# Moving DMA issues and table building on the SyncE and VectorE queues of a fused transformer block with a mixture of experts

## The chip, the cores and the metric

One core of one Trainium2 chip. The metric is the device time of one execution in microseconds (us). Five engines run programs of their own and meet through semaphores: TensorE (PE), VectorE (DVE), ScalarE (ACT), GpSimd (POOL) and SyncE (SP), whose only work here is to issue DMAs. The execution of the kernel before that was profiled took 850.34 us.

## What is computed

```python
x = L0_attn_x                                    # (8, 512, 128)
x = x + 0.5 * ffn(layernorm(x))                  # expert stage 0
x = x + attn(layernorm(x))                       # 16 heads, ALiBi bias, causal
x = x + 0.5 * ffn(layernorm(x))                  # expert stage 1
# ffn(x):
xn = (x - mu) * rsqrt(var + EPS) * ln_gamma + ln_beta
abel_out = gelu(xn @ abel_w + abel_b)
topw, topi = top_k(xn @ moe_gate_w + moe_gate_b, 2)      # 2 of 8 experts
moe_out = sum over picks of softmax(topw) * (gelu(xn @ ew1 + eb1) @ ew2 + eb2)
for i in range(3): moe_out = moe_out @ expm(gens[i])
gate = sigmoid(concat(abel_out, moe_out) @ gc_w + gc_b)
return x + abel_out * (1 - gate) + moe_out * gate
```

## The kernel before

The 4096 rows are held as 8 chunks (CH) of 512 rows, each 4 tiles of 128. The program has a front, expert stage 0, the attention of 8 batches, and expert stage 1.

**Front.** For each chunk g TensorE projects it (L2137), VectorE picks two experts per row (`gate_logits`, L1567, then `gate_top`) and counts places (`gate_place`), ScalarE takes the Gelu of the abel branch (`abel_bias`, L1096), and GpSimd scatters each row twice into `z_rows`, sorted by expert (L814). Two steps of squaring run beside this for the matrix exponentials (L2049, L2050 on PE, L1489 on DVE). At its end `fold_rotation` multiplies the rotation into the second weights (`w2_rot`, DVE L1495 to L1512) and makes the second bias in three bf16 parts (`b2_parts`, signalled by `bias_parts`).

**Tables.** The rows go to the experts in runs: run 0 is chunks 0 and 1, run 1 chunks 2 to 7, runs 2 and 3 are the same for stage 1 (chunks 0 to 5, and 6 and 7). For each run `count_rows` saves the counts (L1629 to L1632), `make_table` works out which expert and which rows each tile of 128 has (L1645 to L1668), and SyncE's `zero_gaps` fills what is unused behind each expert's rows (8 DMAs of 66 KB, L658, after two reads of the counts into registers, L654). `count_rows` of run r waits for the gaps of run r-1.

**Expert stage.** 80 tiles run in 20 quads (q) of four, or 40 pairs (p). SyncE's `load_x` brings a quad: a read of the table into registers (L675) and four DMAs (L679) into one of 6 buffers; four of these (X_TOP) are free early, two need the weights' transposes to be done (`w2T_pe`). Before the first quad of a run, `rows_ready` waits for table, gaps and scattered rows. TensorE waits for `w_ready`, for `expert_bias_in` (three DMAs that ScalarE issues, L1209) and `w1_in`, then transposes quads 0 and 1 (`x_turn`, L2170), and for each pair does `up` (8 products, L2196) and `down` (L2210, L2212). VectorE copies each tile's first weight into one of 5 buffers (`copy_w1`, L1761) and scales the results (`y_out_`, L1714). `beside_experts` lists by pair what else is done; in stage 0 VectorE has `count_rows(1)` and `make_table(1)` at pair 1, `y_places` at 4 and 6. GpSimd meanwhile clears the attention's key buffers (`zero_keys`, L865).

**Between attention and stage 1.** In batch b SyncE stores the abel input of chunk b-1 of stage 1 (`keep_abel(CH+b-1)`, L614), the one of batch 7 only later, inside stage 1's loop of `load_x`. After the batches it runs `zero_gaps(2)`, loads the first weights `w1` (1 MB, L731), whose place held scattered rows until then, waits for the last values of the attention and starts `load_x(1, 0)`.

Each engine takes its program strictly in order, so that whatever stands behind a waiting instruction waits with it.

Of the kernel before, what the change touches and what calls it, by code (L numbers as in the profile page):

```python
# [21 lines left out]
CH = BATCH  # L22
# [4 lines left out]
E = 8  # L27
# [23 lines left out]
X_BUFS, Y_BUFS, W_BUFS, DEEP = 6, 5, 5, CH  # L51
X_TOP = 4
# [111 lines left out]
def macaron_block(nc, x, q_w, q_b, k_w, k_b, v_w, v_b, o_w, o_b, ln_gamma, ln_beta, abel_w, abel_b,  # L164
# [10 lines left out]
    with ctx:  # L175
# [32 lines left out]
        expert_bias = sb("expert_bias", [P, E, ROW], BF16)  # L208
# [76 lines left out]
        b2_parts = piece(3 * ROW // 2).bitcast(BF16).rearrange("p (r n) -> p r n", r=3)  # L285
# [203 lines left out]
        def wait(engine, steps, item, step=None):  # L489
            engine.wait_ge(steps.sem, steps.value(item, step))  # L490
# [96 lines left out]
        def _(sp):  # L587
# [95 lines left out]
                sp.dma_start(ab_all[c], abel_in[SEQ * c:SEQ * (c + 1), :].rearrange("(t p) d -> p t d", p=P)).then_inc(ab_loaded[half], 16)  # L683

            sp.wait_ge(cst, ZEROED + 1)
            for g in range(3):
                keep_abel(g)
            zero_gaps(0)
            for g in range(3, CH - 2):
                keep_abel(g)  # L690
            for q in range(X_TOP):
                load_x(0, q)
            for g in range(CH - 2, CH):
                keep_abel(g)
            sp.wait_ge(w2T_pe, 4)
            for q in range(X_TOP, X_BUFS):
                load_x(0, q)
            zero_gaps(1)
            for q in range(X_BUFS, QUADS):
                store_y(q - X_BUFS)  # L700
# [13 lines left out]
            def batch(b, u, first, later):  # L714
                if b + 3 < BATCH:
                    load_abel_act(b + 3)
                if later >= 1:
                    operands(sp, b + 1, 1 - u, 1)
                if later == 2:
                    operands(sp, b + 2, u, 0)  # L720
                if not first and later >= 1:
                    keep_abel(CH + b - 1)
                if later >= 1:
                    maxima(b + 1, 1 - u)

            over_batches(sp, batch)
            zero_gaps(2)
            for g in range(CH, 2 * CH - 2):
                z_sent_up_to(sp, g)
            x_done(sp, 0, CH - 1)  # L730
            sp.dma_start(w1[:, :, :], w1_rows).then_inc(w1_in, 16)  # L731
            wait(sp, values_ok, BATCH - 1, NG - 1)
            for q in range(QUADS):
                if q == X_BUFS - X_TOP:
                    keep_abel(2 * CH - 2)
                    wait(sp, values_ok, BATCH - 1)
                load_x(1, q)
                if q == X_BUFS - 1:
                    sp.wait_ge(abel_kept, 16 * (CH - 1))
                    for c in range(EARLY_LOADS):  # L740
                        load_abel(c, 0)
                if q == X_BUFS:
                    for c in range(EARLY_LOADS, CH - 1):
                        load_abel(c, 1)
                if q == SWITCH[1] - 2:
                    zero_gaps(3)
# [241 lines left out]
        def _(act):  # L988
# [180 lines left out]
            def experts(layer):  # L1169
                def x_out_(q):  # L1170
                    up_to(act, x_turned, layer, q + 1)
                    if q >= 2:
                        up_to(act, up_ok, layer, 2 * (q - 2) + 2)
                    a_(xnT[q % 2], ps_x[q % 2][:, :], ACT.Identity, bias=cols[:, C_BETA:C_BETA + 1],
                       scale=cols[:, C_GAMMA:C_GAMMA + 1]).then_inc(x_out.sem, 1)

                experts_of = {}

                def hidden(p):
                    q = p // 2  # L1180
                    if p % 2 == 0:
                        run, n = run_of_quad(layer, q)
                        if n == 0:
                            wait(act, tabled, run)
                        experts_of[q] = nc.values_load_multi_w_load_instructions(
                            tables[run % 2][0:1, 0, NT * n:NT * (n + 1)], engines=(mybir.EngineType.Activation,), min_val=0,
                            max_val=E - 1)[1]
                    up_to(act, up_ok, layer, p + 1)
                    if p >= 2:
                        up_to(act, down_ok, layer, p - 1)  # L1190
                    for i in range(2):
                        e = experts_of[q][2 * (p % 2) + i]
                        for j in range(NJ):
                            n = NJ * i + j
                            a_(hid[p % 2][:, i, j, :], ps_up[p % 2][:, P * n:P * (n + 1)], ACT.Gelu,  # L1195
                               bias=hidden_bias[:, j, bass.ds(e, 1)]).then_inc(hidden_ok.sem, 1)

                def abel(c):
                    if c < CH - 1:
                        act.wait_ge(ab_loaded[c >= EARLY_LOADS], 16 * (CH - 1 - EARLY_LOADS if c >= EARLY_LOADS else EARLY_LOADS))  # L1200
                    else:
                        wait(act, abel_biased, 2 * CH - 1)
                    a_(ab_all[c], ab_all[c], ACT.Gelu).then_inc(ab_ok.sem, 1)

                act.wait_ge(ld_bias, 16 * NJ)
                if layer == 0:
                    act.wait_ge(bias_parts, 1)
                    for r in range(3):
                        act.dma_start(expert_bias[r:r + 1, :, :], b2_parts[0:E, r, :]).then_inc(expert_bias_in, 16)  # L1209
                x_out_(0)  # L1210
                x_out_(1)
                for p in range(PAIRS):
                    hidden(p)
                    if p % 2 == 0 and p and p // 2 + 1 < QUADS:
                        x_out_(p // 2 + 1)
                    if layer and p >= 5 and (p - 5) % 3 == 0 and (p - 5) // 3 < CH:
                        abel((p - 5) // 3)
                    beside_experts(layer, p)
# [112 lines left out]
        def _(dve):  # L1331
# [485 lines left out]
            for n in range(2, CH):  # L1817
                gate_logits(n)
                gate_top(n)
                keep_squares(range(3 * n - 6, 3 * n - 5))  # L1820
                gate_place(n)
                if n + 2 < CH:
                    gate_shift(n + 2)
                keep_squares(range(3 * n - 5, 3 * n - 3))
                if n == 2:
                    small_parts()
                if n == 3:
                    make_table(0)
            fold_rotation()

            def reduce_(b, n):

# [80 lines left out]
            def beside_experts(layer, p):  # L1913

                if layer == 0:
                    if p == 1:
                        count_rows(1)
                        make_table(1)
                    if p == 4:
                        y_places(0)  # L1920
                    if p == 6:
                        y_places(1)
                    if p == 20:
                        sum_pairs(0, 0)
                    if p == 22:
                        finish_x(0, 0)
                        attention_stats(0)
                    if p == 23:
                        sum_pairs(0, 1)
                    if p == 25:  # L1930
                        finish_x(0, 1)
                        attention_stats(1)
                    if p == 26:
                        attention_norm(0)
                    if p == 28:
                        x_low(0)
                    if p == 30:
                        attention_norm(1)
                    if p == 32:
                        q_k_low(0)  # L1940
                    if p == 34:
                        x_low(1)
                    if p == PAIRS:
                        q_k_low(1)
                else:
                    if p < NT:
                        normalise(BATCH - 1, p)
                    if p == 5:
                        add_out(BATCH - 1)
                        gate_stats(2 * CH - 1)  # L1950
                    if p == 7:
                        s.step(v.memset(zz(2 * CH - 1)[:, :, :, Z_PLACE + 1:ROW], 0.0))
                        gate_shift(2 * CH - 1)
                    if p == 11:
                        gate_logits(2 * CH - 1)
                        gate_top(2 * CH - 1)
                    if p == 13:
                        gate_place(2 * CH - 1)
                    if p == 15:
                        count_rows(3)  # L1960
                        make_table(3)
                    if p == PAIRS - 2:
                        sum_pairs(1, 0)
                    if p == PAIRS:
                        sum_pairs(1, 1)
# [594 lines left out]
```

## Time and profile before

| | |
|---|---|
| time, median of 3 runs | 848.56 us (847.64 to 850.34) |
| the profiled execution | 850.34 us, of which the span of the profile is 848.6 us |
| PE busy | 678.9 us, 80% |
| DVE busy | 577.2 us, 68% |
| POOL busy | 489.0 us, 58% |
| ACT busy | 414.2 us, 49% |
| chain that ended last | PE 46%, DVE 28%, issue 8%, DMA 4%, ACT 4%, SPq 4% |

The span is what the profiler saw; 1.74 us of the execution lie outside of it. Busy shares are means over stages with different limits. The chain that ended last is followed back from the last instruction and is the better guide; a part called SPq or ACTq is time in which that engine's sequencer issued DMAs or read registers.

### The profile page before, as it was taken

The numbers are of one execution on the slowest core, as the hardware profiler recorded it, in microseconds if no ns is written. First come the engines' busy times: TensorE is split into PE (matmuls) and PEld (weight loads), VectorE is DVE, ScalarE is ACT, GpSimd is POOL, SyncE is SP. The second block draws the span as 40 slices with busy tenths as digits, with TensorE's granted clock in tenths as the row PEclk, the third lists the DMA queues.
The fourth block names the chain that finished last, engine by engine and source line by source line (L and its number), as shares of the span: only waits on it lengthen the run. The fifth ranks groups of instructions, "written<-read, shape, count | busy, mean of one in ns | idle before, by whom it ended". The sixth has DMA issues, their size and how long they took to land.

```text
span 848.6 us, 18400 instructions
## 1 busy us (share of the span) xinstructions
PE 678.9 (80%) x5103; PEld 506.6 (60%) x5103; DVE 577.2 (68%) x2057; ACT 414.2 (49%) x931; POOL 489.0 (58%) x588
## 2 busy tenths in 40 slices
PE   1567874995969898999989999999996878888950
PEld 1457864885965564655656556565653447777840
DVE  3677867888729873866868767686775125686575
ACT  3245322563640464555655556556555555646530
POOL 2567784063205664677868777373645555567772
PEclk9968997999999998999999999999999889989985
DMA  8413432683255304023041230312202135333365
GB/s 214 164 49 100 132 95 66 144 191 79 78 135 148 80 18 101 3 67 92 6 120 34 56 102 4 90 29 52 68 2 64 53 91 164 82 82 92 105 221 166
DMA packets 86703, 77.15 MB, mean 91 GB/s; under 512 B 14497, under 2 KB 72492, under 8 KB 86444
## 3 DMA queue, kind: packets, MB, share of 16 engines
q1 hardware_dynamic: 71240, 51.21, 23.3%
q0 software_dynamic: 8800, 18.93, 7.5%
q10 hardware_dynamic: 6564, 5.83, 2.7%
q8 instruction: 45, 0.74, 0.4%
q14 instruction: 54, 0.44, 0.2%
HBM read 36.79 MB, written 30.34 MB: 79 GB/s over the span
## 4 chain that ended last, share of the span: by engine, by line
PE 46%; DVE 28%; issue 8%; DMA 4%; ACT 4%; SPq 4%; POOL 3%; ACTq 2%; DVEq 2%; POOLq 0%
PE bank L2366 8%; PE bank L2294 8%; PE bank L2341 8%; PE bank L2196 4%; PE pair L2137 3%; DVE mx L1840 2%; PE bank L2210 2%; POOL y_rows L899 2%; DVE mx L1842 2%; SPq L565 2%; DVE arena L1714 2%; DVE arena L1761 2%; DMA y_rows<-arena 2%; DVE table L1666 1%; DVE stat L1343 1%
## 5 line engine op out<-in xcount | busy, mean ns | idle before, releaser
L1260 ACT ACTIVATE arena<-bank 128x512 f32<-128x512 f32 x320 | 186.0, 601 | 171.9 <-PE bank L2341 169.4
L930 POOL TENSOR_SCALAR_AFFINE_SELECT arena<-arena 128x256 f32<-128x256 f32 (+1 forms) x192 | 93.9, 513 | 123.5 <-ACT arena L1260 123.4
L2294 PE MATMUL bank<-kZ,qT 128*128 128x512 f32 (+3 forms) x512 | 148.5, 357 | 16.6 <-DMA kZ<-oT 6.4
L2341 PE MATMUL bank<-qT,kZ 128*128 128x512 f32 (+3 forms) x512 | 156.1, 376 | 2.9 <-DMA qT<-mT_zero 2.1
L1195 ACT ACTIVATE arena<-bank,hidden_bias 128x128 f32<-128x128 f32 x320 | 91.3, 368 | 105.4 <-PE bank L2196 103.9
L2294 PEld LDWEIGHTS bank<-kZ,qT 128*128 128x128 f32 x512 | 87.4, 196 | 64.0 <-issue 18.1
L2196 PE MATMUL bank<-arena 128*128 128x128 f32 x640 | 95.3, 296 | 32.7 <-DVE arena L1761 22.4
L1840 DVE TENSOR_REDUCE mx<-bank 128x1 f32<-128x512 f32 x128 | 87.2, 681 | 47.8 <-PE bank L2268 47.2
L2196 PEld LDWEIGHTS bank<-arena 128*128 128x128 f32 x640 | 83.6, 204 | 41.4 <-issue 36.5
L2366 PE MATMUL bank<-arena,vA 128*9 128x512 f32 (+3 forms) x1024 | 93.9, 446 | 15.8 <-issue 6.4
L2210 PE MATMUL bank<-w_rot,arena 128*128 x640 | 99.6, 293 | 6.1 <-ACT arena L1195 5.9
L899 POOL DMA_INDIRECT y_rows<-arena x80 | 80.6, 1007 | 38.5 <-issue 19.8
L831 POOL DMA_INDIRECT sums<-y_rows,y_place x56 | 55.0, 981 | 78.3 <-DMA y_rows<-arena 63.4
L2341 PEld LDWEIGHTS bank<-qT,kZ 128*128 128x128 f32 x512 | 84.7, 197 | 25.1 <-ACT arena L1260 11.2
L814 POOL DMA_INDIRECT z_rows<-beside_kZ,place x80 | 78.9, 987 | 30.8 <-issue 22.7
L2210 PEld LDWEIGHTS bank<-w_rot,arena 128*128 128x128 f32 x640 | 88.1, 198 | 9.2 <-issue 7.8
L1761 DVE COPY arena<-w 128x256 f32 x160 | 46.9, 318 | 51.3 <-issue 35.4
L1842 DVE TENSOR_REDUCE mx<-bank 128x1 f32<-128x384 f32 x128 | 70.0, 547 | 16.5 <-PE bank L2271 15.1
L1714 DVE TENSOR_SCALAR arena<-bank,arena 128x132 f32<-128x132 f32 x160 | 48.8, 346 | 15.3 <-PE bank L2212 15.2
L1845 DVE TENSOR_REDUCE mx<-bank 128x2 f32<-128x512 f32 x64 | 43.6, 681 | 18.2 <-PE bank L2274 15.7
L814 POOL DMA_INDIRECT z_rows<-w,place x48 | 46.8, 976 | 13.5 <-issue 11.7
L2366 PEld LDWEIGHTS bank<-arena,vA 128*9 128x9 f32 x1024 | 17.1, 89 | 46.8 <-issue 28.6
(275 smaller groups left out, 1246.2 us busy)
## 6 DMA issues: line engine op xcount, KB each, us to landing
arena<-z_rows SPq DMA_DIRECT2D x160, 66.0 KB
qT<-parts SPq DMA_DIRECT2D x42, 128.0 KB
kZ<-parts SPq DMA_DIRECT2D x168, 32.0 KB
y_rows<-arena SPq DMA_DIRECT2D x20, 264.0 KB, 3.4
beside_kZ<-y_rows SPq DMA_DIRECT2D x7, 528.0 KB, 6.9
z_rows<-in_spare SPq DMA_DIRECT2D x4, 528.0 KB, 6.4
z_rows<-in_spare SPq DMA_DIRECT2D x32, 66.0 KB
w<-in_ew SPq DMA_DIRECT2D x2, 1024.0 KB, 6.4
```

The source lines that it names most:

```text
L814: g_.indirect_dma_start(z_rows[run], bass.IndirectOffsetOnAxis(place[g % DEEP][:, k, t:t + 1], 0), zz(g)[:, k, t, :], None).then_inc(z_sen ...
L899: g_.indirect_dma_start(y_rows[run], bass.IndirectOffsetOnAxis(x_[:, t, Z_PLACE:Z_PLACE + 1].bitcast(I32), 0), y_[:, t, :], None).then_inc ...
L930: g_.affine_select(out=cut, in_=cut, compare_op=ALU.is_ge, fill=0.0, base=0, pattern=[[0, 2], [0, blocks], [1, P]], channel_multiplier=-1) ...
L1195: a_(hid[p % 2][:, i, j, :], ps_up[p % 2][:, P * n:P * (n + 1)], ACT.Gelu, bias=hidden_bias[:, j, bass.ds(e, 1)]).then_inc(hidden_ok.sem, 1)
L1260: a_(dst, src, ACT.Exp).then_inc(exp_ok.sem, 1)
L1840: v.tensor_reduce(mx[:, 3, q, t:t + 1], src[:, :], AX.X, ALU.max).then_inc(reduced.sem, 1)
L1842: v.tensor_reduce(mx[:, 2, q, t:t + 1], src[:, 0:384], AX.X, ALU.max)
L2196: last = mm(into, tile(w1_e, j), tile(xnT[q % 2], t), start=True, stop=True)
L2210: mm(into, hid[p % 2][:, i, j, :], w2_rot[:, bass.ds(e, 1), j, :].rearrange("p a n -> p (a n)"), start=(j == 0), stop=False)
L2294: mm(outp, qT[u][:, t, query_tile * P:(query_tile + 1) * P], kZ[u][:, h, 0:keys], start=start, stop=False, skip_group_check=(kind != "full"))
L2341: return mm(outp, kZ[u][:, h, lo:lo + P], qT[u][:, t, lo:SEQ], start=start, stop=True, skip_group_check=(kind != "full"))
L2366: last = mm(ps_o[32 * q:32 * q + HD + 1, kb * P:SEQ], vA[u][:, kb, NG * q + t, :], pT[t % 2][:, q, PT_KB[kb]:PT_KB[kb] + n], start=(kb == ...
```

## The change

It moves work and adds none. On SyncE: all eight `keep_abel` of the front come before `zero_gaps(0)`; the six first `load_x` stand behind both, together; the three DMAs of the expert bias move from ScalarE to SyncE, behind these loads, with their wait for `bias_parts`. After the attention `keep_abel(14)` is done in batch 7, and `zero_gaps(2)` comes behind the load of `w1`. On VectorE: `make_table(0)` moves from the middle of the chunk loop to its end, `count_rows(1)` goes behind it, ahead of `fold_rotation`, and `make_table(1)` behind `fold_rotation`; the two `y_places` come two pairs earlier. Line numbers of the changed kernel are 3 less from the middle of SyncE's program on, and about 8 less in VectorE's and TensorE's.

```diff
@@ SyncE
             sp.wait_ge(cst, ZEROED + 1)
-            for g in range(3):
+            for g in range(CH):
                 keep_abel(g)
             zero_gaps(0)
-            for g in range(3, CH - 2):
-                keep_abel(g)
-            for q in range(X_TOP):
-                load_x(0, q)
-            for g in range(CH - 2, CH):
-                keep_abel(g)
             sp.wait_ge(w2T_pe, 4)
-            for q in range(X_TOP, X_BUFS):
+            for q in range(X_BUFS):
                 load_x(0, q)
+            sp.wait_ge(bias_parts, 1)
+            for r in range(3):
+                sp.dma_start(expert_bias[r:r + 1, :, :], b2_parts[0:E, r, :]).then_inc(expert_bias_in, 16)
             zero_gaps(1)
@@ SyncE, batch
-                if not first and later >= 1:
+                if not first:
                     keep_abel(CH + b - 1)
@@ SyncE, after the batches
-            zero_gaps(2)
             for g in range(CH, 2 * CH - 2):
                 z_sent_up_to(sp, g)
             x_done(sp, 0, CH - 1)
             sp.dma_start(w1[:, :, :], w1_rows).then_inc(w1_in, 16)
+            zero_gaps(2)
             wait(sp, values_ok, BATCH - 1, NG - 1)
             for q in range(QUADS):
                 if q == X_BUFS - X_TOP:
-                    keep_abel(2 * CH - 2)
@@ ScalarE, experts
-                if layer == 0:
-                    act.wait_ge(bias_parts, 1)
-                    for r in range(3):
-                        act.dma_start(expert_bias[r:r + 1, :, :], b2_parts[0:E, r, :]).then_inc(expert_bias_in, 16)
@@ VectorE, front
-                if n == 3:
-                    make_table(0)
+            make_table(0)
+            count_rows(1)
             fold_rotation()
+            make_table(1)
@@ VectorE, beside_experts, layer 0
-                    if p == 1:
-                        count_rows(1)
-                        make_table(1)
-                    if p == 4:
+                    if p == 2:
                         y_places(0)
-                    if p == 6:
+                    if p == 4:
                         y_places(1)
```

The order on SyncE where stage 0 begins, before the change: the two last loads of a quad, then the gaps of run 1. The names: `filled_i` holds the counts, `in_spare` the rows for the gaps, `arena` the quads' buffers.

```order
L675 TENSOR_LOAD table [waits z_sent0,gaps_zeroed,z_sent1,spare_in,tabled]
...
L612 DMA abel_act<-beside_kZ 128x4x128 [waits abel_biased] x2
L675 TENSOR_LOAD table [waits w2T_pe]
...
L679 DMA arena<-z_rows 128x132
L654 TENSOR_LOAD filled_i [waits counted]
```

The same place with the change:

```order
L612 DMA abel_act<-beside_kZ 128x4x128 [waits abel_biased] x7
L654 TENSOR_LOAD filled_i [waits counted]
...
L658 DMA z_rows<-in_spare 16x1056
L675 TENSOR_LOAD table [waits gaps_zeroed,z_sent0,spare_in,z_sent1,tabled,w2T_pe]
...
L679 DMA arena<-z_rows 128x132
L694 DMA expert_bias<-arena 1x8x132 [waits bias_parts]
L694 DMA expert_bias<-arena 1x8x132 x2
L654 TENSOR_LOAD filled_i [waits counted]
```

All stores of the abel branch and the gaps of run 0 now stand ahead of the first load, and the bias stands behind the sixth quad.

VectorE between the chunk loop and stage 0's first weight copy, before:

```order
L1489 COPY_PREDICATED arena<-arena,bank 128x256 [waits square_pe] x6
L1495 COPY oT<-bank 128x128 [waits rot_pe]
...
L1512 COPY w_rot<-bank 128x396 [waits rot_pe] x4
L1512 COPY w_rot<-bank 128x132 [waits rot_pe]
L1757 TENSOR_LOAD table [waits set_dve,tabled,w1_in]
```

And with the change:

```order
L1481 COPY_PREDICATED arena<-arena,bank 128x256 [waits square_pe] x6
L1637 MEMSET offset 128x1 [waits counted]
...
L1621 TENSOR_TENSOR n_of<-filled,fixed 128x8 [waits gaps_zeroed,placed]
L1622 CAST filled_i<-filled 128x8
L1624 COPY filled<-fixed 128x8 [waits counted]
L1487 COPY oT<-bank 128x128 [waits rot_pe]
...
L1504 COPY w_rot<-bank 128x132 [waits rot_pe]
L1637 MEMSET offset 128x1 [waits set_dve,counted]
...
L1749 TENSOR_LOAD table [waits tabled,w1_in]
```

Both tables and the counting now stand around `fold_rotation`, with a wait for the gaps of run 0 (`gaps_zeroed`) ahead of it.

SyncE between the last batch and stage 1, before:

```order
L620 DMA qT<-mT_zero 8x4x512 [waits max_rows]
L654 TENSOR_LOAD filled_i [waits counted]
...
L658 DMA z_rows<-in_spare 16x1056
L731 DMA w<-in_ew 128x8x256 [waits z_sent4,z_sent3,z_sent5,z_sent2,combined,z_sent1,z_sent0]
L675 TENSOR_LOAD table [waits z_sent1,z_sent2,z_sent0,z_sent3,gaps_zeroed,z_sent4,spare_in,z_sent5,tabled,values_ok]
```

And with the change:

```order
L620 DMA qT<-mT_zero 8x4x512 [waits max_rows]
L614 DMA abel_in<-work 128x4x128 [waits abel_biased]
L727 DMA w<-in_ew 128x8x256 [waits z_sent4,z_sent3,z_sent5,z_sent2,combined,z_sent1,z_sent0]
L654 TENSOR_LOAD filled_i [waits counted]
...
L658 DMA z_rows<-in_spare 16x1056
L675 TENSOR_LOAD table [waits z_sent1,z_sent2,z_sent0,z_sent3,gaps_zeroed,z_sent4,spare_in,z_sent5,tabled,values_ok]
```

The store of chunk 6's abel input, with its wait for `abel_biased`, now stands ahead of the weights and of the gaps.

## Rows read from the trace of the kernel before

**Rows 1.** Timeline of DVE, 70 to 110 us: start, us, engine, line, operation, tiles, count.

```profile
73.47 0.42 DVE L1646 TENSOR_TENSOR sums<-n_of,fixed 128x256 f32<-128x256 f32 x1
...
76.83 0.18 DVE L1567 COPY logit<-pair 128x32 f32<-128x32 f32 x1
...
86.71 0.18 DVE L1567 COPY logit<-pair 128x32 f32<-128x32 f32 x1
...
94.20 0.18 DVE L1567 COPY logit<-pair 128x32 f32<-128x32 f32 x1
...
109.10 0.29 DVE L1495 COPY oT<-bank 128x128 f32<-128x128 f32 x1 [0.58 <-PE bank L2056]
```

**Rows 2.** Busy us of the engines in a stretch; then granted clock, DMA.

```profile
77.00:84.00 7.00, 4.81 (x28) 4.57 (x29) 5.04 (x33) 3.97 (x10) 5.48 (x6) 0.56 0.30 92
```

**Rows 3.** Timeline of SP, the DMAs it issued in the front.

```profile
58.76 0.36 SPq L612 DMA_DIRECT2D abel_act<-beside_kZ  x1
60.97 6.89 SPq L658 DMA_DIRECT2D z_rows<-in_spare  x8
...
90.44 13.33 SPq L679 DMA_DIRECT2D arena<-z_rows  x16
...
106.62 6.27 SPq L679 DMA_DIRECT2D arena<-z_rows  x8
```

**Rows 4.** Timeline of ACT: last Gelu of the front, expert bias issues.

```profile
101.84 0.60 ACT L1096 ACTIVATE beside_kZ<-pair 128x512 f32<-128x512 f32 x1 [5.62 <-DVE logit L1567]
...
113.05 2.13 ACTq L1209 DMA_DIRECT2D expert_bias<-arena  x3
```

**Rows 5.** Timeline of PE, the start of expert stage 0.

```profile
116.33 1.06 PE L2170 MATMUL bank<-ident,arena 128*128 128x128 f32 x8 [1.47 <-issue]
118.78 3.65 PE L2196 MATMUL bank<-arena 128*128 128x128 f32 x16 [1.39 <-DVE arena L1761]
...
126.98 0.22 PE L2212 MATMUL bank<-expert_bias,fixed 128*128 x1
138.00 2.04 PE L2196 MATMUL bank<-arena 128*128 128x128 f32 x8 [10.79 <-DVE arena L1761]
...
142.69 1.15 PE L2196 MATMUL bank<-arena 128*128 128x128 f32 x8
```

**Rows 6.** Timeline of DVE, the start of expert stage 0.

```profile
118.00 1.04 DVE L1761 COPY arena<-w 128x256 f32 x4 [2.28 <-issue]
...
121.35 0.16 DVE L1629 TENSOR_TENSOR n_of<-filled,fixed 128x8 f32<-128x8 f32 x1
...
125.94 11.45 DVE L1666 TENSOR_SCALAR table<-sums 128x56 int32<-128x56 f32 x1
```

**Rows 7.** Timeline of POOL beside it.

```profile
123.58 3.40 POOL L787 TENSOR_TENSOR rstd_g<-var_g,fixed 128x16 f32<-128x16 f32 x1
126.94 10.40 POOL L865 MEMSET kZ<- 96x4096 f32 x3
```

**Rows 8.** Timeline of SP between batch 6 and expert stage 1.

```profile
643.36 0.69 SPq L620 DMA_DIRECT2D qT<-mT_zero  x1
646.67 7.12 SPq L658 DMA_DIRECT2D z_rows<-in_spare  x8
659.62 0.41 SPq L731 DMA_DIRECT2D w<-in_ew  x1
```

**Rows 9.** Timeline of ACT in batch 7: the abel input of chunk 6.

```profile
679.50 0.59 ACT L1103 ACTIVATE work<-pair 128x512 f32<-128x512 f32 x1
```

**Rows 10.** Chain that ended last, 683 to 695 us: start, us, what.

```profile
683.93 0.30 SPq L675
...
687.44 0.30 SPq L675
...
690.50 2.13 DMA arena<-z_rows
...
692.67 1.11 PE bank L2170 x4
```

More of the change, by code:

```diff
@@ L685, in _ @@
             sp.wait_ge(cst, ZEROED + 1)
-            for g in range(3):
+            for g in range(CH):
                 keep_abel(g)
             zero_gaps(0)
-            for g in range(3, CH - 2):
-                keep_abel(g)
-            for q in range(X_TOP):
+            sp.wait_ge(w2T_pe, 4)
+            for q in range(X_BUFS):
                 load_x(0, q)
-            for g in range(CH - 2, CH):
-                keep_abel(g)
-            sp.wait_ge(w2T_pe, 4)
-            for q in range(X_TOP, X_BUFS):
-                load_x(0, q)
+            sp.wait_ge(bias_parts, 1)
+            for r in range(3):
+                sp.dma_start(expert_bias[r:r + 1, :, :], b2_parts[0:E, r, :]).then_inc(expert_bias_in, 16)
             zero_gaps(1)
@@ L1915, in beside_experts @@
                 if layer == 0:
-                    if p == 1:
-                        count_rows(1)
-                        make_table(1)
+                    if p == 2:
+                        y_places(0)
                     if p == 4:
-                        y_places(0)
-                    if p == 6:
                         y_places(1)
```

## The prediction
> **What bounds the kernel now.** I read the chain that ended last first, cut at the two places that the change touches, then the timeline of each engine there. The chain is PE's for 46% of the span, but at both places PE waits for something else.
>
> At the start of expert stage 0, PE transposes the first quads at 116.33 [rows 5], 1.15 us after ScalarE has issued the bias (113.05 + 2.13 = 115.18) [rows 4]: the bias is the last thing it waits for. The quads were loaded long before [rows 3]. It runs pairs 0 to 2 from 118.78 to 127.20 and then stands idle for 10.79 us, for a weight copy of VectorE [rows 5]. VectorE is at the last steps of `make_table(1)`: a TENSOR_SCALAR on 56 columns takes 11.45 us and ends at 137.39 [rows 6]. GpSimd has a tensor_tensor from 123.58, and behind it three memsets of the key buffers that end at 137.34 [rows 7]. VectorE's instruction comes free when they end. The Trainium skill says of this (SBUF — State Buffer, "Who interferes with whom") that a VectorE tensor_scalar or copy in a mode that takes two ports and a GpSimd operation lock each other out for the whole instruction; the row agrees.
>
> At the start of expert stage 1 the chain goes over SyncE: it reads the table at 683.93, when the attention's last values come, issues two quads, and PE has the second at 692.67 [rows 10]. The gaps of run 2 (646.67 + 7.12) and `w1` (659.62) were issued far ahead of this, while SyncE had nothing else to do [rows 8].
>
> **The change, front.** Without `make_table(0)` in the chunk loop, the next logits come 3.36 us earlier (73.47 instead of 76.83) [rows 1]. The chunk that followed took 9.88 us (76.83 to 86.71) where the next took 7.49 [rows 1], with a granted clock of 0.56 in that stretch [rows 2], which PE entered out of the pause for the table. Without the pause I take it that the clock stays up: 2.39 us more. If not, this gain is 0. So the last Gelu of the front ends at 101.84 + 0.60 - 5.75 = 96.7 [rows 4], or 99.1 with the lower gain.
>
> SyncE now waits for this Gelu (it stores it) before anything else: behind the wait stand the gaps of run 0, all six loads and the bias. Store 0.36; reading counts, 1.85 (59.12 to 60.97), and eight issues, 6.89 [rows 3]; that ends at 105.8. No row gives the landing of a gap; the nearest is a load of the same 66 KB, 2.13 us from the start of its issue [rows 10], so 1.6 from the end of mine: 107.4. VectorE's loop ends near 102.8 (109.10 less 0.58 and 5.75), the moved table adds 3.36 [rows 1], so VectorE stands at `count_rows(1)` from about 106.1 to 107.4, and `fold_rotation`, its `w_ready` and PE stand behind that. This wait costs nothing of its own, because SyncE needs the same landing and is far later than VectorE from here on.
>
> Six loads of a quad: 13.33 + 6.27 for the issues, with two first reads of 1.85 each [rows 3]: 23.3; the least that rows allow is six times 3.51 (683.93 to 687.44) [rows 10], 21.1. So 130.7. Then the bias, 2.13, and its landing 1.15 after [rows 4, 5]: PE may start at **134.0** instead of 116.33 (131.8 with the quick loads, 136.4 without the clock's gain). The issues that ScalarE loses save nothing, since it was idle there, waiting for PE.
>
> Of these 17.7 us most were lost anyway. From its start PE needs 2.45 us to the first product and 8.42 for pairs 0 to 2 [rows 5]: 144.9, where before it came to the fourth pair at 138.00, 6.9 later. Before, that fourth pair ran at the low clock, eight products in 2.04 us against 1.15 a pair later [rows 5]; the pair took 4.69 and would have taken 2.64. After 134.0 the recovery falls into the pairs before, as it did at 118.78. That gives back 2.05. **Front: +4.8.** The two tables and the counting, 3.36 and about 5 (121.35 to 125.94 and the two last steps, without their stall) [rows 1, 6], lie in VectorE's 20 us of waiting for PE; the gaps of run 1 and the first store of results now stand behind the bias on SyncE, and end at 132.9 + 8.7 = 141.6, ahead of the first results, near 145. `y_places` two pairs earlier is a small operation in the same engine's stage: nothing.
>
> Bounds of the front: with the quick loads +2.6; the floor is the sixth weight copy, which still can't pass the memsets before 137.34 [rows 7], about +0. Without the clock's gain +7.2.
>
> **The change, before stage 1.** SyncE must now wait for the abel input of chunk 6: 679.50 + 0.59 = 680.1 [rows 9]. Store 0.36 and `w1` 0.41 [rows 3, 8]: 680.9. The gaps of run 2, which were over at 653.79, are issued now: 8.74 as in the front, 9.74 as at this place before (644.05 to 653.79) [rows 8]. I take 9.2, since both rows are of the same DMAs. With the landing, 1.6, the first load may start at 691.7 instead of 683.93: **+7.8**, between +7.3 and +8.3, and a little more if the gaps queue behind the 1 MB of `w1`. `w1` itself lands well before the first quad. Nothing covers this: PE already waited for these loads, after a short pause. The store that is gone from between loads 1 and 2 frees 0.5 us of SyncE that PE does not wait for.
>
> Sum: +4.8 + 7.8 = +12.6. The profiled execution took 850.34 (848.6 in its span), which gives 862.9; it was the slowest of the three runs shown, and on their median of 848.56 the sum is 861.2. I give the latter.
>
> **The rivals.**
>
> *The front is later.* Either the clock's gain fails, or VectorE's copies meet GpSimd. From the first step of `fold_rotation` to the first copy were 8.90 us (109.10 to 118.00) [rows 1, 6]; now 107.4 + 0.5 + 8.9 + 4.5 = 121.3. GpSimd's tensor_tensor begins at 123.58 and with the memsets holds until 137.34 [rows 7]. Two microseconds of delay push the first copies behind it: the first product at 137.9 instead of 136.4, front +6.3. Where the clock's gain fails, it is +7.2. Forecast 863.2. With only the fifth copy behind it the sum stays as it is, since PE wants that one after 137. The rule of the Trainium skill named above (SBUF — State Buffer, "Who interferes with whom") makes this rival: by it every copy that starts in the window waits for its end, as the TENSOR_SCALAR of the rows did.
>
> *The front is cheaper*, with the quick loads and an early recovery: +2.4, so 858.8.
>
> *Stage 1 hides its late start.* Its pairs wait for ScalarE and for GpSimd's scatters too; if one of these, and not its start, sets its end, the 7.8 vanish: 853.4. Against it: all of that work is tied to the pairs of the same stage, in program order.
>
> *Faster.* The loop's 5.75 us reach the end: 842.8. It decides at 110.6: PE would have to have the bias by then (116.33 - 5.75), with 27 issues of SyncE after 107.4, and stage 1 would have to hide its start. The rows of SyncE speak against both.
>
> *No change*: both delays are hidden, 848.6.
>
> **How the numbers follow.** The forecast, 861.2: 0.47. Later front, 863.2: 0.27. Cheaper front, 858.8: 0.12. Stage 1 hides: 0.06. Something costs 5 us more, say the 1 MB ahead of the gaps: 0.04. No change 0.02, faster 0.02. The range reaches from a cheaper front with the short gaps to a later front with queued gaps, and one us of the runs' own spread at each side: 856.5 to 866.5. This kernel can be told from no change by 0.3%, 2.5 us: slower 0.95, same 0.03, faster 0.02.
>
> **What would show it.** In the profile after: last Gelu of the front near 96.7; PE's first transposes of stage 0 near 134, just behind SyncE's three bias issues; no table step of 11 us on VectorE, and no pause of PE near 130 to 138 between pairs; pair 3 near 145; the gaps of run 2 issued from about 681, the first load near 691.7. It is wrong if PE starts stage 0 before 128 or if the time from SyncE's first load to the end in stage 1 shrinks.

## The result, and the profile after

The change made the kernel slower: 862.1 us (median, 859.8 to 863.4) against 848.4 (847.6 to 850.3), a ratio of 1.0163, 95% interval 1.0139 to 1.0186. Its profiled execution has a span of 861.7 us where the one before had 848.6. A repetition (e11) gave 861.9 us and 1.0144 (1.0102 to 1.0186). Each ratio below is to the kernel before as it was run beside that experiment, where its median was 850.0 to 851.5 us; a ratio is therefore the better guide than a median, and a price in us that is read from a ratio is that share of 848.4.

**The chunk loop.** VectorE's logits of the chunks in the profile after (timeline of DVE: start, us, engine, line, operation, tiles, count, and in brackets the wait before; line 1559 is 1567 of before). They answer to [rows 1]:

```profile
74.18 0.18 DVE L1559 COPY logit<-pair 128x32 f32<-128x32 f32 x1
...
81.59 0.18 DVE L1559 COPY logit<-pair 128x32 f32<-128x32 f32 x1
...
103.77 0.42 DVE L1638 TENSOR_TENSOR sums<-n_of,fixed 128x256 f32<-128x256 f32 x1
...
108.89 0.17 DVE L1621 TENSOR_TENSOR n_of<-filled,fixed 128x8 f32<-128x8 f32 x1 [1.70 <-DMA z_rows<-in_spare]
```

The chunk that took 9.88 us takes 7.41 now, like its neighbours, and the granted clock from 77 to 84 us is 1.00, where [rows 2] have 0.56. The last row but one is the moved table, the last one the moved counting: it waited 1.70 us for the gaps of run 0.

**SyncE and PE at stage 0**, where [rows 3, 4, 5] stand before. The timeline of SP in the kernel after:

```profile
99.77 6.89 SPq L658 DMA_DIRECT2D z_rows<-in_spare  x8
110.98 19.17 SPq L679 DMA_DIRECT2D arena<-z_rows  x24
130.20 2.27 SPq L694 DMA_DIRECT2D expert_bias<-arena  x3
134.91 6.99 SPq L658 DMA_DIRECT2D z_rows<-in_spare  x8
```

The timeline of PE there, same kernel:

```profile
111.81 6.00 PE L2057 MATMUL bank<-arena 128*128 128x132 f32 x32
133.60 1.94 PE L2160 MATMUL bank<-ident,arena 128*128 128x128 f32 x8 [15.79 <-issue]
135.62 2.63 PE L2186 MATMUL bank<-arena 128*128 128x128 f32 x16
...
143.58 1.11 PE L2186 MATMUL bank<-arena 128*128 128x128 f32 x8
...
146.07 1.13 PE L2186 MATMUL bank<-arena 128*128 128x128 f32 x8 [0.31 <-ACT arena L1191]
```

All 24 loads and the bias are issued in one piece from 110.98 to 132.47, and PE's transposes start at 133.60 after a pause of 15.79 us. The gaps of run 1 end at 134.91 + 6.99 = 141.90, ahead of the first results, as forecast. In the kernel before this pause was 1.47 us, but one of 10.79 us followed before pair 3 [rows 5]; that one is gone. Pair 3 starts at 143.58 (138.00 before), pair 4 at 146.07 (142.69): the front costs 3.4 us by then. The profiles of the experiments below agree on this difference, though both of its ends lie earlier in them: pair 4 comes at 144.77 in e11 (the same kernel) and 144.79 in e1 (the same front), and at 140.97 to 141.50 in e2, e3 and e4, which have the front of before. Two stretches of the same kernel (window, its length, busy us of PE, PEld, DVE, ACT and POOL, then granted clock, DMA share and GB/s):

```profile
107.00:117.00 10.00, 6.58 (x31) 6.29 (x32) 4.62 (x17) 0.00 (x0) 7.56 (x9) 0.53 0.43 109
...
137.00:144.00 7.00, 5.48 (x48) 5.05 (x47) 3.66 (x13) 3.79 (x13) 0.63 (x1) 1.00 0.26 68
```

The products of `fold_rotation`'s weights ran at 0.53 and took 6.00 us (timeline above, L2057), behind a pause of PE of 5.24 us. Before, they took 3.83 us. But they took 5.1 to 5.4 us in e2, e3 and e4 too, whose front is that of before, so how much of the 6.00 us the pause cost stays open.

**VectorE and GpSimd there**, against [rows 6, 7]. The timeline of DVE in the kernel after:

```profile
122.68 0.35 DVE L1658 TENSOR_SCALAR table<-sums 128x56 int32<-128x56 f32 x1
...
125.08 0.90 DVE L1753 COPY arena<-w 128x256 f32 x4 [1.80 <-issue]
127.09 11.08 DVE L1753 COPY arena<-w 128x256 f32 x3 [1.11 <-issue]
```

And its timeline of POOL:

```profile
124.33 2.93 POOL L783 TENSOR_TENSOR rstd_g<-var_g,fixed 128x16 f32<-128x16 f32 x1
127.23 10.40 POOL L861 MEMSET kZ<- 96x4096 f32 x3
```

The table's TENSOR_SCALAR that took 11.45 us takes 0.35. Now the fifth weight copy (the first of three in the row at 127.09) waits for the memsets, while PE has nothing to do either.

**The way to stage 1**, against [rows 8, 10]. The timeline of SP in the kernel after:

```profile
684.97 0.36 SPq L614 DMA_DIRECT2D abel_in<-work  x1
685.58 1.30 SPq L727 DMA_DIRECT2D w<-in_ew  x1
688.71 7.04 SPq L658 DMA_DIRECT2D z_rows<-in_spare  x8
699.16 16.75 SPq L679 DMA_DIRECT2D arena<-z_rows  x19
```

The chain that ended last, same kernel (start, us, what):

```profile
695.23 2.23 DMA z_rows<-in_spare
...
697.64 0.29 SPq L675
```

And its timeline of PE at the transposes of stage 1:

```profile
702.88 1.09 PE L2160 MATMUL bank<-ident,arena 128*128 128x128 f32 x4 [9.03 <-DMA arena<-z_rows]
706.24 1.11 PE L2160 MATMUL bank<-ident,arena 128*128 128x128 f32 x4 [2.28 <-DMA arena<-z_rows]
```

The store of chunk 6's abel input waits for its data (684.94), the gaps of run 2 are issued until 695.75 and landed 2.23 us after the last issue began, and the first read of the table comes at 697.64 instead of 683.93, 13.71 later. The attention's own end had shifted by 4.9 (the abel input is made at 684.35 instead of 679.50), so the tail costs 8.9 at this read. From the second transposes to the end of the span there are 155.5 us (706.24 to 861.7), before 155.9 (692.67 to 848.6): stage 1 hides next to nothing.

### The profile page after: what moved, and what is told of

Its sections match the earlier page's. It is cut to its first block, busy times and chain, and to the rows that moved or that the text cites. A ratio compares the mean times of both kernels' runs of the same rounds, so it can differ in the third digit from the quotient of the medians.

```text
span 861.7 us, 18401 instructions
## 1 busy us (share of the span) xinstructions
PE 676.8 (79%) x5103; PEld 504.6 (59%) x5103; DVE 578.5 (67%) x2057; ACT 413.5 (48%) x931; POOL 488.8 (57%) x588
## 4 chain that ended last, share of the span: by engine, by line
PE 46%; DVE 24%; issue 10%; SPq 5%; DMA 4%; ACT 4%; POOL 3%; ACTq 2%; DVEq 1%; POOLq 0%
PE bank L2356 8%; PE bank L2284 8%; PE bank L2331 7%; PE bank L2186 5%; PE pair L2127 3%; PE bank L2200 3%; DVE mx L1833 2%; DVE mx L1835 2%; SPq L565 2%; DVE arena L1706 2%; POOL y_rows L895 2%; DVE stat L1335 1%; DVE arena L1753 1%; PE pair L2379 1%; DMA y_rows<-arena 1%
## 5 line engine op out<-in xcount | busy, mean ns | idle before, releaser
L2186 PE MATMUL bank<-arena 128*128 128x128 f32 x640 | 92.7, 290 | 24.0 <-DVE arena L1753 12.3
L2186 PEld LDWEIGHTS bank<-arena 128*128 128x128 f32 x640 | 81.1, 198 | 32.3 <-issue 29.4
L1753 DVE COPY arena<-w 128x256 f32 x160 | 58.0, 388 | 55.0 <-issue 36.8
L1170 ACT ACTIVATE arena<-bank,cols 128x512 f32<-128x512 f32 x40 | 31.8, 795 | 49.7 <-PE bank L2160 49.7
```

The source lines that it names most:

```text
L2186: last = mm(into, tile(w1_e, j), tile(xnT[q % 2], t), start=True, stop=True)
```

## The experiments

**Each place alone.** The first kernel keeps the change's front and has the tail of before; the second has only the change's tail.

```diff
@@ e1, from the kernel with the change
-                if not first:
+                if not first and later >= 1:
                     keep_abel(CH + b - 1)
...
             over_batches(sp, batch)
+            zero_gaps(2)
...
             sp.dma_start(w1[:, :, :], w1_rows).then_inc(w1_in, 16)
-            zero_gaps(2)
...
                 if q == X_BUFS - X_TOP:
+                    keep_abel(2 * CH - 2)
@@ e2, from the kernel before: the same lines the other way round
```

> The kernel with the change, but SyncE's tail as before: the store of the abel input of chunk 6 inside the loads of stage 1, and the gaps of run 2 ahead of the load of w1. Theory (both places cost, they add up): the front alone, +3.4 to +5 us on the kernel before (848.4), so 852 to 853.5, and the first load of stage 1 starts when the attention's last values come, with PE's second transposes 8.7 us later. Rival (stage 1 hides its late start, and the front costs all of the 13.7): 861 to 862.

Measured: 1.0043 (1.0019 to 1.0066) of the kernel before, profile 850.8 us. That is 3.6 us, with 1.6 to 5.6 in its interval, and the late start of stage 1 is gone.

> The kernel before with the change's tail alone: the store of chunk 6 in batch 7, the gaps of run 2 behind the load of w1. Theory: +8 to +9 us, 856.4 to 857.4, with the second transposes of stage 1 8 to 9 us after their time before. Rival (stage 1 hides it): 848 to 849.

Measured: 1.0072 (1.0040 to 1.0104), profile 855.6 us: 6.1 us by the ratio, with 3.4 to 8.8 in its interval, a little under what was expected. The second transposes came at 700.16, 7.5 later than in the profile before, while chunk 6's abel input was made 1.2 earlier. Counted from that input's end to the second transposes, which leaves out what the stages ahead of it did, the way took 12.6 us before and 21.3 in e2, in e3 and with the change (21.0 in e11): the tail costs 8.4 to 8.7 us in each of the four. The rival fell in both: stage 1 does not hide its start.

**Which of the tail's two moves costs.**

```diff
@@ e3, from the kernel before
-                if not first and later >= 1:
+                if not first:
                     keep_abel(CH + b - 1)
...
                 if q == X_BUFS - X_TOP:
-                    keep_abel(2 * CH - 2)
@@ e4, from the kernel before
             over_batches(sp, batch)
-            zero_gaps(2)
...
             sp.dma_start(w1[:, :, :], w1_rows).then_inc(w1_in, 16)
+            zero_gaps(2)
```

> The kernel before, with only the store of the abel input of chunk 6 moved into batch 7; the gaps of run 2 stay ahead of w1. Theory (what costs is that SyncE waits for this store's data near 680 with the gaps behind it): 7 to 9 us slower than the kernel before, as the whole tail. Rival (the order of gaps and w1 is what costs): no change.

Measured: 1.0101 (1.0076 to 1.0126), 8.6 us.

> The kernel before, with only the gaps of run 2 put behind the load of w1; the store of chunk 6 stays inside the loads of stage 1. Theory: w1 is issued near 660 and the gaps behind it are over near 670, 14 us before the first load; no change, within 1 us. Rival (the gaps behind 1 MB on the same queue delay the loads): 3 to 8 us slower.

Measured: 0.9996 (0.9980 to 1.0012): nothing. The timeline of SP with the store alone (e3):

```profile
681.40 0.37 SPq L614 DMA_DIRECT2D abel_in<-work  x1
683.94 7.04 SPq L658 DMA_DIRECT2D z_rows<-in_spare  x8
...
694.79 8.91 SPq L679 DMA_DIRECT2D arena<-z_rows  x12
```

The timeline of SP with the swap alone (e4):

```profile
659.57 0.39 SPq L730 DMA_DIRECT2D w<-in_ew  x1
661.78 7.02 SPq L658 DMA_DIRECT2D z_rows<-in_spare  x8
684.65 5.36 SPq L679 DMA_DIRECT2D arena<-z_rows  x8
```

With the swap alone the gaps are over at 668.80, long before the values that the loads wait for. With the store alone everything behind it starts at 681.40. The price is not in the DMAs, whose number and order hardly differ, but in the wait that one store of 0.37 us puts ahead of them.

**What the memsets hold back.** GpSimd's three memsets beside stage 0 are taken away from both kernels; ScalarE clears the key buffers instead, in twelve operations, one to a pair.

```diff
@@ e7 from the kernel before, e8 from the kernel with the change
-                zero_keys(0, 0)
-                zero_keys(0, 1)
                 z_sent_up_to(pool, CH - 1)
-                zero_keys(1, 0)
...
+                    if 4 <= p < 16:
+                        zero_heads(p - 4)
...
+            def zero_heads(n):
+                u, pair = divmod(n, NH // 2)
+                if n == 0:
+                    for g in range(CH):
+                        z_sent_up_to(act, g)
+                a_(kZ[u][0:ROW_MAX, 2 * pair:2 * pair + 2, :],
+                   ident[0:ROW_MAX, 0:1].unsqueeze(2).to_broadcast([ROW_MAX, 2, SEQ]),
+                   ACT.Copy, scale=0.0).then_inc(keys_zeroed[u], 1)
```

> The kernel before, with the three memsets of GpSimd beside stage 0 (10.4 us) replaced by twelve of ScalarE's copies with scale 0, one in each of pairs 4 to 15. Theory (VectorE's 11.45 us step in make_table(1) is a wait for these memsets): that step takes 0.2 to 0.4 us, PE's pause of 10.8 us before pair 3 is gone, and the kernel is 6 to 10 us faster, 838.5 to 842.5, less what twelve operations of 0.9 us on ScalarE cost. Rival (the step is slow for another reason, such as its conversion to integers, or GpSimd's tensor_tensor): it stays at 11 us and the time is 848 to 850.

Measured: 0.9870 (0.9826 to 0.9914), 840.3 us: 11 us by the ratio, a little more than expected. The timeline of DVE in this kernel at the same table step:

```profile
124.90 0.18 DVE L1675 TENSOR_SCALAR table<-sums 128x56 int32<-128x56 f32 x1
```

Its timeline of POOL at that time:

```profile
123.34 2.93 POOL L787 TENSOR_TENSOR rstd_g<-var_g,fixed 128x16 f32<-128x16 f32 x1
```

And its timeline of ACT, one of the twelve new operations:

```profile
133.33 1.06 ACT L1138 ACTIVATE kZ<-ident 96x1024 fp32r<-96x1024 f32 x1
```

The step takes 0.18 us and PE reaches pair 3 at 125.8. The theory held: nearly all of the 11.45 us of [rows 6] was a wait for GpSimd's memsets. It was not a wait for its tensor_tensor, which by the records runs from 123.34 to 126.27 here, around the step of 0.18 us at 124.90.

> The kernel with the change, with GpSimd's three memsets beside stage 0 replaced by twelve operations of ScalarE, as in e7 of the kernel before, which was 1.3% faster than the kernel before (profile 839.1 us). Theory (the change's front looks cheap only because its late start falls into the time that the memsets cost anyway): PE still starts stage 0 near 133, pair 4 near 144 to 146, so the time stays within 2 us of the change's 862.1, and the front now costs about 15 us against e7 instead of 3.4. Rival (front and memsets are two separate costs): 851, 11 us under the change, as e7 is under the kernel before.

Measured: 863.1 us (862.3 to 863.8), 1.0143 (1.0114 to 1.0172): with the change, nothing is won by taking the memsets away. PE's first transposes of stage 0 in this kernel:

```profile
132.66 1.94 PE L2169 MATMUL bank<-ident,arena 128*128 128x128 f32 x8 [16.63 <-issue]
...
145.47 1.13 PE L2195 MATMUL bank<-arena 128*128 128x128 f32 x8 [0.31 <-ACT arena L1200]
```

Pair 4 starts at 145.47; in e7 it started at 130.4. The same front that cost 3.4 us at pair 4 beside the memsets costs 15 us there without them, and with the tail the two kernels are 21.4 us apart by their profiles (860.5 and 839.1).

**The bias.**

```diff
@@ e5, from the kernel with the change: SyncE
-            sp.wait_ge(bias_parts, 1)
-            for r in range(3):
-                sp.dma_start(expert_bias[r:r + 1, :, :], b2_parts[0:E, r, :]).then_inc(expert_bias_in, 16)
@@ e5, ScalarE: these lines back, as before
```

> The kernel with the change, but the three bias DMAs are issued by ScalarE again, as before. PE can then start stage 0 near 119, not 133.6. Theory (the memsets of the key buffers block VectorE's weight copies until 137.6 anyway, so the early start buys only pairs that then wait): 0 to 2 us faster than the change's 862.1, that is 860 to 862, with a new idle time of PE of about 10 us behind pair 1 or 2. Rival (the wait for the bias behind 24 loads is the whole cost of the front, 4 to 5 us): 857 to 858.

Measured: 861.0 us (858.5 to 862.2), 1.0108 (1.0061 to 1.0155). The median is where the theory had it, but the ratio is 9.2 us over the kernel before, nearer to the rival's 8.6 to 9.6, and its interval, 5 to 13 us, holds both: the time doesn't tell them apart. The trace shows what happens at stage 0. The timeline of PE in this kernel:

```profile
116.23 0.65 PE L2161 MATMUL bank<-ident,arena 128*128 128x128 f32 x4 [0.73 <-DVEq L1331]
...
135.93 2.05 PE L2187 MATMUL bank<-arena 128*128 128x128 f32 x8 [7.87 <-DVE arena L1754]
```

Its timeline of DVE:

```profile
122.61 0.90 DVE L1754 COPY arena<-w 128x256 f32 x4 [1.78 <-issue]
124.62 11.76 DVE L1754 COPY arena<-w 128x256 f32 x5 [1.11 <-issue]
```

Its timeline of POOL:

```profile
125.03 10.40 POOL L858 MEMSET kZ<- 96x4096 f32 x3
```

PE has its bias and transposes at 116.23, 17 us before the change's kernel, and stops before pair 2 for 7.87 us, for the copy that stands behind the memsets (the row at 124.62). Pair 4 starts at 142.57, 3.5 earlier than in the profile of the change and 2.2 earlier than in e11 and e1, so a little more than the theory's 2. So the bias behind the loads is what sets the start, and the memsets take most of what an earlier start would give. By chunk 6's abel input e5 is 2.0 earlier than the profile of the change and 0.8 later than e11: a gain of this size is lost in what the stages between vary by (see below), and how much of it the whole time keeps is not shown.

**VectorE's part alone.** As in the change's diff for VectorE, with SyncE and ScalarE of before.

> The kernel before with the change's VectorE part alone: both tables and the counting around fold_rotation, the two y_places two pairs earlier; SyncE and ScalarE as before. Theory (that work is covered on both sides by the memsets' block): the last Gelu of the front ends near 97 instead of 102.4, the first product of stage 0 comes near 121 instead of 118.8, and pair 4 within 1.5 us of its 142.7, since VectorE's copies again wait for the memsets; the time is within 2 us of the kernel before. Rival (the quicker chunk loop reaches the end): 4 to 6 us faster.

Measured: 0.9973 (0.9949 to 0.9997), 2.3 us faster, with 0.3 to 4.3 in its interval: close to the theory's bound of 2, and under the rival's 4 to 6 except for the end of the interval. The timeline of DVE in this kernel, its copies of first weights:

```profile
121.85 1.01 DVE L1761 COPY arena<-w 128x256 f32 x4 [1.79 <-issue]
...
126.39 10.04 DVE L1761 COPY arena<-w 128x256 f32 x2 [1.21 <-PE bank L2194]
```

Its timeline of PE, pairs 0 and 1 and then pair 3:

```profile
122.49 3.75 PE L2194 MATMUL bank<-arena 128*128 128x128 f32 x16 [5.95 <-DVE arena L1761]
...
136.38 2.05 PE L2194 MATMUL bank<-arena 128*128 128x128 f32 x8 [5.44 <-DVE arena L1761]
```

PE again waits for the memsets (5.44 us before pair 3). Pair 4 starts at 140.30, 2.4 earlier than in the profile before, where 1.5 was the most that was expected, but only 0.7 to 1.2 earlier than in e2, e3 and e4. It is the one part of the change that gains. If the parts of the front add up, which no run tests, it puts SyncE's and ScalarE's part with e1 at about 3.6 + 2.3 = 6 us, an estimate to which each interval adds 2 us either way.

**Both gains together.** e9 is e7 with VectorE's part; e10 is e7 with only `make_table(0)` at the end of the loop.

> The kernel before with both edits that were not slower: the key buffers cleared by ScalarE (e7) and the change's VectorE part (e6). Theory: with no memset to wait behind, only the place of the tables is left; they move 5 us of VectorE's work from pair 1 to ahead of the first product, so within 2 us of e7, 838 to 842. Rival (the chunk loop that is 5.75 us shorter reaches the end once the memsets are gone): 834 to 836.

Measured: 0.9966 (0.9946 to 0.9986), 846.3 us: slower than e7, and outside of both expectations.

> As e7, and of the change only make_table(0) moved to the end of the chunk loop; count_rows(1) and make_table(1) stay at pair 1. Theory: the shorter loop (5.75 us) less the table at its end (3.4) brings w_rot 2.4 us earlier, but the loads of quads 0 and 1 wait for the table now; PE starts near 115 instead of 115.8, 0 to 2 us faster than e7, 838 to 840.5. Rival: the loads behind the later table hold PE until after 118, 2 us slower than e7.

Measured: 0.9926 (0.9902 to 0.9951), 844.3 us: slower than e7 too, by 4 us in the medians and more than the rival's 2. The two intervals just touch, but no run of e10 (843.2 at the least) is as fast as the slowest of e7 (840.9). The timeline of SP in e10 up to the store of quad 0's results:

```profile
108.89 12.70 SPq L679 DMA_DIRECT2D arena<-z_rows  x16
...
133.16 7.31 SPq L658 DMA_DIRECT2D z_rows<-in_spare  x8
140.51 0.58 SPq L647 DMA_DIRECT2D y_rows<-arena  x1
```

The same timeline of SP in e7:

```profile
90.01 13.13 SPq L679 DMA_DIRECT2D arena<-z_rows  x16
...
122.61 6.92 SPq L658 DMA_DIRECT2D z_rows<-in_spare  x8
129.57 0.58 SPq L647 DMA_DIRECT2D y_rows<-arena  x1
```

The timeline of POOL in e10, its first gather of results:

```profile
167.16 1.06 POOL L831 DMA_INDIRECT sums<-y_rows,y_place  x1 [39.93 <-DMA y_rows<-arena]
```

And the timeline of POOL in e7, the same gather:

```profile
160.40 1.06 POOL L831 DMA_INDIRECT sums<-y_rows,y_place  x1 [34.13 <-DMA y_rows<-arena]
```

PE's pair 5 starts at 132.9 in e7 and e10. But the later table holds SyncE's loads back (108.89 instead of 90.01), the gaps of run 1 and the first store stand behind them, and the store of quad 0 comes at 140.51 instead of 129.57. SyncE goes on from there at its own pace, and GpSimd's gather, which waits for the stores of run 0, starts 6.8 us later. The profiles are 5.5 us apart (844.6 and 839.1), and 4.9 of that stand at chunk 6's abel input (673.73 and 668.87), so the time is lost between pair 5 and there. That the late stores and gathers are the cause is argued from the traces; no run took it apart. e9 is 3.0 us behind e7 at pair 4 already (133.37 and 130.38), because its first product waits for the tables; what else it loses is not settled. e7 is the fastest version.

**The change again**, beside e9 and e10.

> The kernel with the change once more, on the chip of e9 and e10: 1.4% to 1.9% slower than the kernel before.

Measured: 1.0144 (1.0102 to 1.0186), profile 858.9 us. Its timeline of PE at the start of stage 0:

```profile
131.95 1.94 PE L2160 MATMUL bank<-ident,arena 128*128 128x128 f32 x8 [16.44 <-issue]
133.96 3.72 PE L2186 MATMUL bank<-arena 128*128 128x128 f32 x16
```

The same kernel starts stage 0 1.65 us earlier here, and its sixteen products take 3.72 us instead of 2.63.

## Why the prediction was right, and which of its steps were not

861.2 us was forecast, 862.1 measured. Both costs were where the prediction had them, and for its reasons. That the total is within 1 us is in part luck: the front came out 1.4 us smaller than its term, the tail about 1 larger, and 1.5 us between them belong to no term. Point by point:

- *The chunk loop, 5.75 us shorter.* Right: the last Gelu ends at 97.5 (96.7 forecast; 95.7 in e11). The slow chunk took 7.41 instead of 9.88 us at a granted clock of 1.00, as assumed.
- *SyncE's queue and PE's start.* Right, by two errors that offset each other. Counting began at 108.9, not 107.4; the six loads took 21.3 us (108.9 to 130.2), near the least that the rows allowed and not the 23.3 taken, because the pauses of over 1 us that a few issues showed before did not come. PE started at 133.6 (134.0 forecast). In e11 the first error is absent: counting began at 107.1, the bias was issued by 130.8, and PE started at 131.95, which is the prediction's 131.8 for quick loads. The landing of the bias took 1.1 us in both, as taken.
- *VectorE's wait for the gaps "costs nothing of its own".* Right in its result, but what hangs on it was larger than worked out. PE stood idle with it, and the products of the weights took 6.00 us at a granted clock of 0.53. The first copy came at 125.08 instead of 121.3: 1.5 us of this is the later counting, the rest the way from there. Only PE's wait for the bias covered these 3.8 us.
- *The front, +4.8.* Mis-sized: 3.4 by pair 4, and 3.6 by the ratio of e1. The largest part is the way from PE's start to pair 3, 9.98 us where 10.87 was taken. Half of the difference is the 2.45 us to the first product, which was 2.02: before, PE waited 1.39 us for the first weight copy [rows 5], and now the copy was long there. The other half is pairs 0 to 2, 7.96 us instead of 8.42, with sixteen products in 2.63 us instead of 3.65; in e11, where these took 3.72 us, the pairs took 8.30. PE's start gave 0.4 more. The recovery of the clock gave back 2.20 us at pair 3 where 2.05 was taken: the pair takes 2.49 us at full clock, and the prediction's 2.64 stands in no row.
- *The tail, +7.8.* Right in kind, and small by one microsecond: 8.9 at the first read of the table, 8.7 at the second transposes, and by the ratios 8.6 in e3 and 6.1 in e2, whose intervals hold 8.7. The gaps' issues and landing were as taken; the issue of `w1` took 1.30 us instead of 0.41. The two spans differ by 13.1. Of that 3.4 stood at pair 4, 4.9 at the abel input of chunk 6, 13.7 at the first read of the table, and 0.6 less at the end. The 1.5 us between the first two arose in the rest of stage 0 and the attention, and are no more than what one kernel differs by there from run to run: from pair 4 to that abel input the profile after took 538.3 us and the one before 536.8, but e11, the same kernel as the one after, took 536.7, and e3, whose program up to there is nearly the one before, took 539.8.
- *The later front*, the rival with 0.27, needed copies that meet GpSimd's tensor_tensor. They did meet, at 125.08, and were not held: by the records, four copies in 0.90 us inside the operation that runs from 124.33 to 127.26. e6 (three copies from 123.96 on, in 122.78 to 125.71) and the table step of e7 show the same. This condition was wrong; only the copy next to the memsets waits.
- *The cheaper front*, the rival with 0.12, had both its conditions met: the loads were quick, and the way to pair 3 was shorter. The front's 3.4 us lie about midway between its 2.4 and the forecast's 4.8, so 0.12 was low for it.
- *The range.* The terms that the prediction names for its ends, without an amount for queued gaps, give 857.3 and 865.1, not 856.5 and 866.5. The measured time lies within both. The 1 MB ahead of the gaps cost nothing in e4.
- *Stage 1 hides its late start*, *faster* and *no change* fell with the result, with e2 and with e3.

The Trainium skill's rule (SBUF — State Buffer, "Who interferes with whom") that a two-port VectorE operation and a GpSimd operation exclude each other for the whole instruction agrees with the memsets: 11.08 us in the profile after for three copies that otherwise take 0.29 each, and e7. It does not agree with the tensor_tensor beside the four copies, nor beside e7's table step of 0.18 us. The profile's spans of GpSimd are rough, but all of these lie well inside the recorded operation, and there the measurement decides.

## What to carry to other kernels

A queue that runs in order makes a cheap DMA expensive by what it waits for: one store of 0.37 us, moved ahead of DMAs that had been issued during idle time, cost 8.6 us, while reordering the DMAs themselves cost nothing. Before a price is put on a late start, look at what would have stopped the engine anyway, and say which of the two is late; the same front cost 3.4 us beside a stall and 15 without it. Compare several profiles before a microsecond between two of them is explained: one kernel's stage 0 started 1.65 us apart in two. And when a profile shows a small VectorE instruction of many microseconds, look at what GpSimd does at that time before touching VectorE.

## What the runs showed of the hardware

- A held VectorE instruction waits for the whole row of three memsets, not for the one that is running: 11.45 us before, 11.1 in e11 for a single copy, against 3.47 us for one memset.
- By the records it mostly starts before the first memset does: 1.0 us before in the kernel before (125.94 and 126.94), 0.1 in the profile after, 0.4 in e5; but in e6 the row that holds it starts 0.7 after (126.39 and 125.67). The end of GpSimd's tensor_tensor, or the memset's real start, may lie in that time; the profile's spans of GpSimd are rough, and no run separates them.
- Clearing the same buffers on ScalarE takes 1.06 us for 96 x 1024 elements, in twelve operations between its other work, and made the kernel 1.3% faster than three memsets of 3.5 us on GpSimd.
- The longest of the 24 issues of loads took 1.25 us in the kernel before and 0.39 after the change, the median 0.33 in both. So the pauses do not belong to the instruction: the loads took 19.17 us in one piece after the change, with five reads of the table among them, and 13.33 + 6.27 in two before, with four [rows 3].
